# Expert stage: GpSimd's bias addition placed between the wait for finished rows and their scatters

## The edit

The wait for `y_ready` is split from `scatter_y`. In each iteration GpSimd now waits for the finished rows of the tile five back, then adds the bias of the tile one back (instead of two back, ahead of that wait), and then issues the scatters of the finished rows.

```diff
+            def result_ready(i, n, u, e):
+                pool.wait_ge(S["y_ready"], i + 1)
+
             def scatter_y(i, n, u, e):
-                pool.wait_ge(S["y_ready"], i + 1)
                 apart(pool)
                 for k in range(2):
                     pool.indirect_dma_start(
...
             def tile_iteration(at):
-                at(2, with_bias)
+                at(5, result_ready)
+                at(1, with_bias)
                 at(5, scatter_y)
```

## What the kernel has to compute

```python
logits = xf @ router_w
gate_vals, idx = jax.lax.top_k(logits, 2)
gates = softmax(gate_vals)
out = 0
for e in range(8):
    h = relu(xf @ w1[e] + b1[e]) @ w2[e] + b2[e]
    y = layernorm(xf + h, gamma[e], beta[e])
    w = sum(where(idx == e, gates, 0))
    out = out + w[:, None] * y
# result: h_before + out
```

## Baseline

| | before |
|---|---|
| median of 3 runs | 934.31 us (933.13 to 937.79) |
| the profiled execution, its own time | 936.52 us |
| its span in the trace | 934.7 us |
| TensorE matmul / VectorE / ScalarE / GpSimd busy | 801.3 / 761.1 / 570.1 / 501.4 us |
| mean granted TensorE clock | 0.952 |
| longest shares of the chain that ended last | PE 57%, DVE 21%, issue 9% |

### Its profile

How to read it: one execution, slowest core, us unless ns; L and a number is a source line. 1 busy time by engine, 2 the same in 40 slices (tenths; PEclk the granted TensorE clock), 3 DMA queues, 4 the chain that set the end, 5 groups by cost and what they waited for, 6 DMA issues and landing times.

```text
span 934.7 us, 27895 instructions
## 1 busy us (share of the span) xinstructions
PE 801.3 (86%) x7821; PEld 677.8 (73%) x7822; DVE 761.1 (81%) x3194; ACT 570.1 (61%) x1536; POOL 501.4 (54%) x660
## 2 busy tenths in 40 slices
PE   0698999889999999999999549999999999999910
PEld 0698999866677777777776428988888889988810
DVE  1668878834789989999989546999999999999987
ACT  2443334025899999999998406666666666666510
POOL 3000000000177888887788764677777777877750
PEclk9999999998999999999999569999999999999965
DMA  8634430053012121212121138222222222322389
GB/s 147 133 63 88 88 62 2 1 146 115 23 53 62 53 62 57 61 56 62 54 62 56 58 92 301 71 73 70 70 75 70 70 73 66 85 70 69 115 291 379
DMA packets 68634, 84.19 MB, mean 90 GB/s; under 512 B 12115, under 2 KB 52742, under 8 KB 68154
## 3 DMA queue, kind: packets, MB, share of 16 engines
q1 hardware_dynamic: 52727, 53.27, 21.7%
q0 software_dynamic: 12256, 22.50, 7.7%
q10 hardware_dynamic: 3555, 7.23, 2.4%
HBM read 48.15 MB, written 35.71 MB: 90 GB/s over the span
## 4 chain that ended last, share of the span: by engine, by line
PE 57%; DVE 21%; issue 9%; DMA 4%; ACT 4%; SPq 2%; DVEq 1%; ACTq 1%; POOL 1%; POOLq 0%
PE ps L694 9%; PE ps L953 8%; PE ps L794 5%; DVE arena L1063 4%; PE ps L769 3%; DVE arena L1397 3%; PE ps L780 3%; PE ps L843 3%; PE ps L942 3%; PE ps L829 3%; PE ps L848 2%; PE ps L775 2%; PE ps L862 2%; PE ps L944 2%; PE ps L943 2%
## 5 line engine op out<-in xcount | busy, mean ns | idle before, releaser
L605 POOL DMA_INDIRECT y_tokens<-arena x184 | 183.7, 998 | 84.2 <-DVE arena L1418 42.5
L578 POOL DMA_INDIRECT x_slots<-arena x192 | 190.6, 993 | 58.1 <-POOL arena L576 45.4
L953 PE MATMUL ps<-arena 128*128 x1472 | 180.6, 276 | 0.2 <-ACT arena L1660 0.2
L953 PEld LDWEIGHTS ps<-arena 128*128 128x128 f32 x1472 | 171.6, 192 | 1.6 <-issue 0.3
L1660 ACT ACTIVATE arena<-ps,b_t 128x256 f32<-128x256 f32 x368 | 144.2, 474 | 27.1 <-issue 14.9
L694 PE MATMUL ps<-wt,arena 128*128 128x128 f32 x960 | 118.0, 280 | 12.0 <-DVE arena L1063 12.0
L694 PEld LDWEIGHTS ps<-wt,arena 128*128 128x128 f32 x960 | 112.7, 195 | 13.4 <-DVE arena L1063 13.4
L942 PE MATMUL ps<-arena 128*128 128x256 f16 x368 | 101.3, 275 | 13.0 <-DVE arena L1366 10.2
L583 POOL MEMSET arena<- 128x258 f32 x1 | 0.3, 317 | 194.2 <-DVE arena L1314 194.2
L943 PE MATMUL ps<-arena 128*128 128x256 f16 x368 | 100.9, 274 | 0.0
L944 PE MATMUL ps<-arena 128*128 128x256 f16 x368 | 100.8, 274 | 0.0
(11 more groups left out here) (216 smaller groups left out, 1811.3 us busy)
## 6 DMA issues: line engine op xcount, KB each, us to landing
arena<-x_slots SPq DMA_DIRECT2D x92, 130.0 KB, 2.3
h<-h_rows SPq DMA_DIRECT2D x1, 5440.0 KB
arena<-y_tokens SPq DMA_DIRECT2D x17, 320.0 KB
out<-h ACTq DMA_DIRECT2D x17, 320.0 KB, 3.5
arena<-x_in SPq DMA_DIRECT2D x64, 84.5 KB
arena<-x_in SPq DMA_DIRECT2D x56, 78.0 KB
h_rows<-h SPq DMA_DIRECT2D x32, 128.0 KB
arena<-y_tokens SPq DMA_DIRECT2D x1, 3200.0 KB, 15.0
```

Source lines behind the costliest of these rows:

```text
L578: pool.indirect_dma_start(xs_dram, bass.IndirectOffsetOnAxis(ap=slot_i[n][0:rows, t, k:k + 1], axis=0), row[n][0:rows, k, t, :], None).the ...
L605: pool.indirect_dma_start(y_dram, bass.IndirectOffsetOnAxis(ap=y_id[n % YBUF][:, k:k + 1], axis=0), y_sl[n % YBUF][:, k, :], None, bounds_ ...
L953: ins = pe.matmul(ps[6 + m][:, 128 * k:128 * k + 128], hid[m][:, c, 128 * k:128 * k + 128], w2_sb[:, bass.ds(e, 1), c, :].rearrange("p o n ...
```

## Forecast, written ahead of the run

It took TensorE and VectorE as nearly full, with GpSimd's bias addition holding VectorE up. About 0.10 us for some 75 loop tiles made 7 us, of which 5 were kept: 929 us, range 919 to 941.

## Measured

New time over old: 0.9856, so faster.

The kernel takes 921.61 us (median of six runs, 919.38 to 924.90) where the kernel before, run beside it, took 935.47 us: a ratio of 0.9856, 95% interval 0.9822 to 0.9890. That is 13.9 us less. The profiled execution took 921.47 us, its span is 919.7 us.

A forecast was written before the change was run, and what follows sets the result against it.

The forecast's parts named there:

- VectorE and TensorE nearly full, GpSimd not the limit: Expert stage, in 70 us: TensorE busy for 66.40, VectorE for 66.75, GpSimd for 52.69; a tile about 3.6 us.
- No wait becomes critical: GpSimd's addition still comes two VectorE iterations ahead of its use; scatters, 1.0 us each, keep slack in four result buffers.
- It will start right behind the sum, as the one at 716.47 did, and hit line 1391 nearly every time: GpSimd's bias addition, 0.72 us, would follow VectorE's sum and hold up the two-element product, once per round.
- One hit a round at 0.75 us, 3.50 us a round, a gain of 0.10 us a tile: VectorE's round: 2.75 + 0.75 = 3.50 us against 3.60; over some 75 loop tiles 7 us, of which 5 kept.
- The price before, 7.21 us for two rounds: VectorE's rounds between sums before: 4.46 us with two hits plus 2.75 without any, 3.60 each.
- The strongest way to the other side: Average collision before already under 0.75 us per tile; 0.1 us more for 90 tiles gives 943 us; slower 0.19.

## Afterwards

### Why the prediction was half right

**The main cause.** The expert stage was slowed by GpSimd's bias addition and VectorE's instructions holding each other up. Before, the addition met VectorE's gate product (0.40 us a tile where it takes 0.15 free) and the pair that finishes the rows (0.87 where it takes 0.62). After, it meets the normalising pair instead (0.99 where it took 0.64). The three together fell from 1.91 to 1.76 us a tile; 0.158 us before rounding, for 92 tiles, is 14.6 us, and 13.9 us were measured (17.1 in the stage itself, 328.7 to 311.6 us). That this is the cause was shown by taking the long addition away in the order of before, with GpSimd kept as busy by a memset that reads nothing and with one column added per tile: 912.8 us, TensorE busy for the whole of a 250 us window, the stage 304.5 us long. With the same replacement in the new order it took 911.0 us, the stage 305.2, so without the long addition the order is worth next to nothing.

**VectorE and TensorE nearly full, GpSimd not the limit.** Right. With the long addition taken away the limit was TensorE, busy for 250.00 of 250 us.

**No wait becomes critical.** Right, and more than that: GpSimd's wait for finished rows ahead of the scatters went from 28.3 to 0.9 us in 250 us. This could look like the cause. It was a consequence: in the order of before with the long addition taken away, where nothing about this wait was changed, it fell to 8.6 us, and the time by 20 us.

**"It will start right behind the sum, as the one at 716.47 did, and hit line 1391 nearly every time".** This is the step that failed. The addition at 716.47 in the trace of before was not released by VectorE's sum at all: GpSimd's scatter before it ran until 715.48 + 0.98 = 716.46. These two lines of the kernel before show that scatter, and the normalising pair when nothing meets it:

```profile
715.48 0.98 POOL L605 DMA_INDIRECT y_tokens<-arena  x1 [0.30 <-issue]
...
717.47 0.59 DVE L1397 TENSOR_SCALAR arena<-arena 128x128 f32<-128x128 f32 x2
```

That the addition stood 0.07 us behind the sum's end (715.99 + 0.41 = 716.40) was how the two rounds happened to lie; in 600 to 850 us of that trace no addition is marked as having waited for a sum. In the kernel after, the additions that the sum did release, nine in that window, start 0.26 to 0.28 us behind it; the others follow GpSimd's own scatter, which in the middle of a block ends some 0.32 us behind the sum (at 706.40, the sum at 706.08). By then the gate product, recorded as starting before the sum has ended, at 706.00, is through: its mean is 148 ns, and none of the 72 ran beside an addition. The next instruction, the subtraction for the lower half that reads PSUM, is not held (414 ns, 413 before), and the addition meets the normalising pair.

**One hit a round at 0.75 us, 3.50 us a round, a gain of 0.10 us a tile.** Mis-sized for that reason. The hit on the normalising pair costs 1.07 - 0.59 = 0.48 us in the middle of a block, and the round there was 3.23 us, under the 3.31 us a tile at which TensorE ran with the long addition taken away. The loop gained 3.60 - 3.43 = 0.17 us a tile, not 0.10: less than the 3.60 - 3.23 of that round, since the round at the start of each unrolled block stayed long (about 5.05 us), and since some rounds of before already took 3.16 to 3.34 us. And it gained this on all 92 tiles, not on 75. So the sum came to 5 us (929 us forecast) where 13.9 were measured; the direction was right, but the collision that remained was another than the one it named. That 921.6 us still lies within its 919 to 941 us is owed to the width of that range.

**The price before, 7.21 us for two rounds.** Right as a rate: 3.60 us a tile over 250 us.

**The strongest way to the other side**, that each round would now pay 0.75 us in full, rested on the same misplaced start and fell with it.

**Which instructions were held.** The Trainium skill, "SBUF — State Buffer", section "Who interferes with whom", says that a VectorE instruction with two SBUF inputs contends with a GpSimd instruction that reads SBUF, that a tensor_scalar can contend when it runs in a two-port mode, and that an instruction with at most one SBUF input outside those modes does not. The trace agrees: the gate product (two SBUF inputs) took 0.89 us in a collision against 0.14, the normalising pair (tensor_scalar) 1.07 against 0.59, and the lower-half subtraction, which reads PSUM and one SBUF tile, took 0.41 us in both kernels, although between 600 and 850 us 33 of 69 of them before and 61 of 72 after lay beside an addition. The sum has the same kind of inputs, but it met only one addition.

### What to carry to other kernels

When an addition on GpSimd and VectorE's instructions hold each other up, ask which VectorE instruction the GpSimd instruction will meet, and behind what it truly starts: a start that coincides with a release in the trace may have been set by the end of the engine's own previous instruction. A wait that vanishes with a change isn't yet its cause; remove the suspected hold, leave the rest as it was, and see whether the wait goes by itself. Here adding the bias of the younger tile, a change of one lag, alone gave the whole gain (921.4 us, the whole change 921.6), and placing the wait first without it gave no less (912.7 us, of whose lead over the whole change 7.0 us lay ahead of the stage). Taking the long addition away in the order of before shortened the stage, first sum to last, to 304.5 us where the change left 311.6: that much the addition still cost.

### What the runs showed of the hardware

An instruction that was held could appear in the trace as started before the addition that held it: in the kernel before, the gate product stands from 716.33 for 0.89 us and the addition from 716.47. Recorded starts therefore didn't tell which of the two would be held.

The wake-up of GpSimd from a wait was longer than the 0.07 us that the forecast took: 0.26 us from the sum's end to an addition that it released (616.67 to 616.93), and 0.26 to 0.28 in all nine cases between 600 and 850 us.

In the runs that put a memset in the place of the long addition, the memset of 128x512, which reads nothing, hardly held the gate product: in the order of before, 30 of 75 memsets ran beside one, which took 0.22 us at most (mean of all 159 ns). The normalising pair it did hold, if less than the addition: that pair rose from 0.59 us to a mean of 52.0/74 = 0.70 us a tile in the order of before and 59.9/75 = 0.80 in the order of after. So these two runs took the long read away, and with it the hits on the other two lines, but not every hit on VectorE. The finishing pair met only four memsets, so what a memset would do to it is as good as unseen.
